# Attention's row maxima: two 48-row matmuls on the two 64-row halves of the array, in place of two 112-row matmuls

## The chip, the cores and the metric

The kernel runs on one core of a Trainium2 chip. The metric is device time in microseconds, from the first to the last instruction and what the device adds around them; lower is better. Times quoted here are the median of three runs.

## The reference, cut to what matters

The network is an attention block followed by a convolution block, all in float32. The part that matters here is the attention of layer 0, for 4 images of 2304 tokens and 8 heads of 48 channels:

```
q = q + local_q
attn = softmax(einsum('bhnd,bhmd->bhnm', q, k) * scale)
out = einsum('bhnm,bhmd->bhnd', attn, v)
```

Everything else (the two depthwise convolutions, the projections, the layer norms, the MLP with its global response norm) stays as it is.

## The kernel before, in words

Float32 products are made from float32r parts: a number is split into a rounded part (hi) and what is left (lo), and a product of two numbers is the sum of three matmuls, hi with hi, hi with lo, lo with hi. For the scores this is folded into the rows of the array. A head has 48 channels; `q` holds q's rounded part in rows 0 to 47 and q's low part in rows 64 to 111 (`KB = 64`); `k_hi` holds k's rounded part in both places; `k_lo` holds k's low part in both. Rows 48 to 63 are zero in `q`. One matmul over rows 0 to 111 (`MROW = 112`) with `k_hi` thus gives hi times hi plus lo times hi. Row 112 carries the negated row maximum of the query (ones in `k_hi`), so that the scores come out with the maximum subtracted.

The attention stage (`attend_stage`) walks over 32 heads (4 images by 8 heads). A head has 54 steps: 6 chunks of 384 queries by 9 pairs of key tiles of 128 keys. In one step TensorE does, in this order: four score matmuls of step n (`scores`, L995: two key tiles, each with `k_hi` and `k_lo`), two matmuls of one unit of maxima (`maxima`, L977), and four product matmuls of step n - 4 (`products`, L1009: e_hi and e_lo, two tiles each). Every sixth or so step adds a `combine` (L1017, three small matmuls that turn and normalise the output) or a `turn` (L1025, a transposition that makes a row of the maxima).

The maxima run ahead: a unit of maxima takes 128 queries as weights and two chunks of 384 keys as the moving operand, writes them into the two banks of `ps_m`, and VectorE reduces both over the keys (L915). There are 54 units per head too; unit u of head h is done 42 steps ahead of the step with the same number (`MAX_FROM = 12`), so 42 units of the first head run before any scores, spread over `ps_m` and the banks of the scores.

ScalarE takes the exponential of the scores (L883) and rounds it (L852); GpSimd (L842) and VectorE (L908) take turns at its low part. Order on each engine is the program's order; waits are semaphores. `maxima` waits for `mx_red` (the reduction before it has freed the banks) and, at unit 0 of a head, for `q_k_hi_in` (the head's q and k_hi have landed). SyncE's queue loads head g + 1 (`load`, L773 on) as soon as the scores of head g - 1 are done: k_hi, q_hi, k_hi, q_lo, then k_lo twice, then v. It also moves the row of maxima into row 112 of `q` and stores the output. For head 0 the loads are shared between SyncE's and ScalarE's queues.

The matmuls of the maxima before:

```python
for half in range(2):
    k0 = (2 * pair + half) * CHUNK
    last = pe.matmul(bank[:, half], q[0:MROW, par, t * P:(t + 1) * P],
                     k_hi[0:MROW, par, k0:k0 + CHUNK], start=True, stop=True)
last.then_inc(mx_done[u % 2], 1)
```

Of the kernel before, what the change touches and what calls it, by code (L numbers as in the profile page):

```python
# [16 lines left out]
P = 128  # L17
# [635 lines left out]
def attend_stage(nc, ident, q_in, k_in, v_in, out, nb=B):  # L653
# [27 lines left out]
    with ExitStack() as ctx:  # L681
        def sb(name, shape, dt=F32):
            return ctx.enter_context(nc.sbuf_tensor(f"a_{name}", shape, dt))
# [5 lines left out]
            return ctx.enter_context(nc.semaphore(f"a_{name}"))  # L689

        q = sb("q", [P, 2, N], F32R)
        k_hi = sb("k_hi", [P, 2, N], F32R)
        k_lo = sb("k_lo", [P, 2, N], F32R)
        v = sb("v", [P, 2, KT, ROW + 2], F32R)
# [74 lines left out]
        @block.sync  # L769
        def _(sp):  # L770
            def load(g):

                b, h = g // HEADS, g % HEADS  # L773
                sp.wait_ge(q_k_hi_in, g * 64)
                at_least(sp, s_done, (g - 1) * STEPS)
                if g == 1:
                    sp.wait_ge(made_dve, MADE)
                for first_row, src in ((0, qh_v), (KB, ql_v)):
                    sp.dma_start(f32(k_hi[first_row:first_row + HD, g % 2]), kh_v[b, h]).then_inc(q_k_hi_in, 16)
                    sp.dma_start(f32(q[first_row:first_row + HD, g % 2]), src[b, h]).then_inc(q_k_hi_in, 16)  # L780
                sp.wait_ge(k_lo_in, g * 32)
                if g == 1:
                    sp.wait_ge(made_k_lo, 4)
                for first_row in (0, KB):
                    sp.dma_start(f32(k_lo[first_row:first_row + HD, g % 2]), kl_v[b, h]).then_inc(k_lo_in, 16)
                sp.wait_ge(v_in_sem, g * 16)
                at_least(sp, o_done, (g - 1) * STEPS)
                sp.dma_start(f32(v[:, g % 2, :, 0:ROW]), v_v[b, h]).then_inc(v_in_sem, 16)

            sp.wait_ge(made_dve, 4)  # L790
            sp.dma_start(f32(k_hi[0:HD, 0]), kh_v[0, 0]).then_inc(q_k_hi_in, 16)
            sp.dma_start(f32(q[0:HD, 0]), qh_v[0, 0]).then_inc(q_k_hi_in, 16)
            sp.wait_ge(made_k_lo, 2)
            sp.dma_start(f32(k_lo[0:HD, 0]), kl_v[0, 0]).then_inc(k_lo_in, 16)
            sp.dma_start(f32(v[:, 0, :, 0:ROW]), v_v[0, 0]).then_inc(v_in_sem, 16)

            def row(h, half):
                sp.wait_ge(row_out, h * 2 + half + 1)
                sp.dma_start(f32(q[MROW:MROW + 1, h % 2, half * (N // 2):(half + 1) * (N // 2)]).rearrange(
                    "o (t p) -> o t p", p=P), mx_row[:, half]).then_inc(row_in[half], 16)  # L800

            def store(h, c):
                sp.wait_ge(o_made, h * NCH + c + 1)
                at_least(sp, stored, (h * NCH + c) * 16)
                sp.dma_start(out_v[h // HEADS, h % HEADS, c], o_tok[:, c % 2]).then_inc(stored, 16)

            row(0, 0)
            for h in range(NHEAD):
                if h + 1 < NHEAD:
                    load(h + 1)  # L810
                if h:
                    store(h - 1, NCH - 1)
                row(h, 1)
                for c in range(NCH - 1):
                    if c == 3 and h + 1 < NHEAD:
                        row(h + 1, 0)
                    store(h, c)
            store(NHEAD - 1, NCH - 1)
            sp.wait_ge(stored, NHEAD * NCH * 16)
# [136 lines left out]
        @block.tensor  # L956
        def _(pe):
            pe.wait_ge(made_pool, 3)
            pe.wait_ge(made_dve, MADE)
            pe.wait_ge(made_k_lo, 4)  # L960
            free = [None]

            def take_ps_x(sem_, count):
                if free[0] is not None:
                    at_least(pe, *free[0])
                free[0] = (sem_, count)

            def maxima(h, par, u):
                t, pair = divmod(u, NCH // 2)
                if u == 0:  # L970
                    pe.wait_ge(q_k_hi_in, (h + 1) * 64)
                held = u - 3 if isinstance(h, int) and h == 0 and u < AHEAD else u - 1
                at_least(pe, mx_red[held % 2], h * HALF + held // 2 + 1)
                bank = max_bank(h, u)
                for half in range(2):
                    k0 = (2 * pair + half) * CHUNK
                    last = pe.matmul(bank[:, half], q[0:MROW, par, t * P:(t + 1) * P],  # L977
                                     k_hi[0:MROW, par, k0:k0 + CHUNK], start=True, stop=True)
                last.then_inc(mx_done[u % 2], 1)

            def scores(h, par, n):
                c, r = divmod(n, PAIRS)
                cols = slice(c * CHUNK, (c + 1) * CHUNK)
                if n == 0:
                    pe.wait_ge(k_lo_in, (h + 1) * 32)
                if n in (0, HALF):
                    pe.wait_ge(row_in[n // HALF], (h + 1) * 16)
                at_least(pe, e_made, h * STEPS + n - 1)
                if isinstance(h, int) and h == 0 and n < 2:
                    for odd in range(2):  # L990
                        pe.wait_ge(mx_red[odd], AHEAD // 2)
                for t in range(2):
                    keys = slice((2 * r + t) * P, (2 * r + t + 1) * P)
                    for part in (k_hi, k_lo):
                        last = pe.matmul(ps_s[:, n % 2, t, 0:CHUNK], part[0:MROW + 1, par, keys], q[0:MROW + 1, par, cols],  # L995
                                         start=part is k_hi, stop=part is k_lo)
                last.then_inc(s_done, 1)

            def products(h, par, n):
                c, r = divmod(n, PAIRS)  # L1000
                if n == 0:
                    pe.wait_ge(v_in_sem, (h + 1) * 16)
                if r == 0:
                    at_least(pe, o_out, h * NCH + c)
                pe.wait_ge(e_hi_made, h * STEPS + n + 1)
                wait_lo(pe, h, n)
                for j, part in enumerate((e_hi, e_lo)):
                    for t in range(2):
                        last = pe.matmul(ps_o[0:ROW + 1, 0:CHUNK], v[:, par, 2 * r + t, 0:ROW + 1], part[:, slot(par, n), t],  # L1009
                                         start=r == 0 and j == 0 and t == 0, stop=r == PAIRS - 1 and j == 1 and t == 1)  # L1010
                last.then_inc(o_done, 1)

            def combine(h, c):
                take_ps_x(o_made, h * NCH + c + 1)
                pe.wait_ge(o_out, h * NCH + c + 1)
                for t in range(3):
                    last = pe.matmul(ps_x[:, t * (HD + 1):(t + 1) * (HD + 1)], o_t[:, c % 2, t * P:(t + 1) * P],  # L1017
                                     comb[:], start=True, stop=True)
                last.then_inc(comb_done, 1)

            def turn(h, par, half):

                take_ps_x(row_out, h * 2 + half + 1)
                pe.wait_ge(mx_fin, h * 2 + half + 1)
                pe.transpose(ps_x[0:HQ, 0:P], mx[:, par, half * HQ:(half + 1) * HQ], ident[:]).then_inc(row_turned, 1)  # L1025

            def body(h, par, main, prev, nxt):
                if prev:
                    free[0] = (o_made, (h - 1) * NCH + NCH - 1)
                for n in range(STEPS):  # L1030
                    if main:
                        scores(h, par, n)
                    unit = max_unit(h, par, n, main, nxt)
                    if unit is not None:
                        maxima(*unit)
                    if main and n in COMB_AT:
                        combine(h, COMB_AT[n])
                    if prev and n + STEPS in COMB_AT:
                        combine(h - 1, COMB_AT[n + STEPS])
                    if nxt and n == FOLD_0_AT + TURN_LAG:  # L1040
                        turn(h + 1, 1 - par, 0)
                    if main and n == FOLD_1_AT + TURN_LAG:
                        turn(h, par, 1)
                    if prev and n < LAG:
                        products(h - 1, 1 - par, n - LAG + STEPS)
                    if main and n >= LAG:
                        products(h, par, n - LAG)

            bodies(body, pe)
# [604 lines left out]
```

## Time and profile before

| what | value |
|---|---|
| median of 3 runs | 5624.83 us |
| lowest and highest run | 5623.9 and 5631.85 us |
| span of the profiled execution | 5616.7 us |
| PE busy in the span | 5384.7 us (96%) |
| ACT, DVE, POOL busy | 70%, 67%, 37% |
| granted TensorE clock, mean | 0.984 |

The profiled execution's own time is given as its span alone, from the first to the last instruction; the runs are some 8 us longer than this span. PE is TensorE's matmuls, PEld its weight loads, DVE is VectorE, ACT is ScalarE, POOL is GpSimd, SP is SyncE. A busy engine is one whose recorded instructions cover the time; matmuls overlap in the record, since the end of one is modelled and lies after the start of the next. The shares over the whole span are an average over seven stages, of which attention is the longest.

### The profile page before, as it was taken

Reading aid. Unit: us, or ns where it says so; the run is one execution under the profiler, and the core shown is the slowest. Engines: PE = TensorE matmul, PEld = TensorE weight load, DVE = VectorE, ACT = ScalarE, POOL = GpSimd, SP = SyncE. Lnnn points to the kernel's source line nnn. Section 1 sums busy time; section 2 is a strip of 40 time slices with the busy share of each in tenths; the row PEclk is TensorE's granted clock in tenths of the full one; section 3 lists DMA queues with packets and bytes.
Section 4 is the critical chain, followed back from the end, with each engine's and each line's share of the span. In section 5 each row is a group of like instructions: output and inputs, shape, how many; then the busy total and the mean of one; then the engine's idle time right before and its main releaser. Section 6 shows DMA issues by size and latency. Waiting matters only on the chain. (4 is left out here: it accounts for less than half of the span.)

```text
span 5616.7 us, 88790 instructions
## 1 busy us (share of the span) xinstructions
PE 5384.7 (96%) x31248; PEld 5133.8 (91%) x31248; DVE 3777.4 (67%) x5933; ACT 3918.6 (70%) x5629; POOL 2102.2 (37%) x1028
## 2 busy tenths in 40 slices
PE   7889989999999999999999999999897889999999
PEld 7879978999999999999999999999897878989898
DVE  4456657777777777777777777777554545655555
ACT  6755537888888888888888888888726754434353
POOL 0013324666666666666666666666500000000000
PEclk9999988999999999999999999999999999999999
DMA  4467852213131131312213122131185431111111
GB/s 133 126 175 252 263 193 49 36 31 56 31 56 31 35 52 30 56 31 39 48 31 56 31 43 44 31 56 31 31 274 145 127 75 30 52 34 47 39 39 47
DMA packets 516709, 419.25 MB, mean 75 GB/s; under 512 B 342896, under 2 KB 497200, under 8 KB 506672
## 3 DMA queue, kind: packets, MB, share of 16 engines
q1 hardware_dynamic: 488432, 379.21, 28.6%
q10 hardware_dynamic: 27840, 34.37, 1.8%
q8 instruction: 255, 4.18, 0.3%
q14 instruction: 182, 1.49, 0.1%
HBM read 252.72 MB, written 160.43 MB: 74 GB/s over the span
## 5 line engine op out<-in xcount | busy, mean ns | idle before, releaser
L842 POOL TENSOR_TENSOR a_e_lo<-a_e_full,a_e_hi 128x768 fp32r<-128x768 f32 x864 | 1942.4, 2248 | 1290.0 <-ACT a_e_hi L852 1290.0
L915 DVE TENSOR_REDUCE a_mx_part<-a_ps_m 128x2 f32<-128x768 f32 x1700 | 1627.7, 957 | 731.2 <-PE a_ps_m L977 717.9
L883 ACT ACTIVATE a_e_full<-a_ps_s 128x768 f32<-128x768 f32 x1728 | 1405.2, 813 | 462.9 <-PE a_ps_s L995 462.9
L852 ACT ACTIVATE a_e_hi<-a_e_full 128x768 fp32r<-128x768 f32 x1728 | 1450.3, 839 | 0.0
L995 PE MATMUL a_ps_s<-a_q,a_k_hi 113*128 113x384 f32 x3456 | 1170.6, 339 | 1.7 <-DVE a_mx_part L915 1.7
L995 PE MATMUL a_ps_s<-a_q,a_k_lo 113*128 113x384 f32 x3456 | 1167.8, 338 | 0.0
L1009 PE MATMUL a_ps_o<-a_e_hi,a_v 128*97 128x384 f32 x3456 | 916.2, 346 | 5.1 <-ACT a_o_t L858 3.8
L977 PE MATMUL a_ps_m<-a_k_hi,a_q 112*128 112x384 f32 x3400 | 881.3, 340 | 28.1 <-DMA a_q<-q_lo 27.4
L1009 PE MATMUL a_ps_o<-a_e_lo,a_v 128*97 128x384 f32 x3456 | 882.1, 336 | 0.0
L908 DVE TENSOR_TENSOR a_e_lo<-a_e_full,a_e_hi 128x768 fp32r<-128x768 f32 x864 | 825.0, 955 | 36.6 <-ACT a_e_hi L852 36.6
L995 PEld LDWEIGHTS a_ps_s<-a_q,a_k_hi 113*128 113x128 f32 x3456 | 650.0, 188 | 22.6 <-issue 2.2
L977 PEld LDWEIGHTS a_ps_m<-a_k_hi,a_q 112*128 112x128 f32 x3400 | 625.7, 190 | 36.2 <-issue 27.7
L995 PEld LDWEIGHTS a_ps_s<-a_q,a_k_lo 113*128 113x128 f32 x3456 | 653.9, 189 | 0.0
L1009 PEld LDWEIGHTS a_ps_o<-a_e_lo,a_v 128*97 128x97 f32 x3456 | 560.1, 162 | 43.1
L1009 PEld LDWEIGHTS a_ps_o<-a_e_hi,a_v 128*97 128x97 f32 x3456 | 530.2, 163 | 69.9 <-ACT a_o_t L858 38.6
L1345 ACT ACTIVATE m_h_hi<-m_hid 128x384 fp32r<-128x384 f32 x288 | 150.8, 525 | 328.4 <-DVE m_hid L1453 164.2
L250 DVE TENSOR_TENSOR c_x_lo<-c_x_raw,c_x_hi 128x288 fp32r<-128x288 f32 x192 | 135.3, 704 | 336.3 <-ACT c_x_hi L223 326.9
L1331 ACT ACTIVATE m_hid<-m_ps_h,m_par 128x384 f32<-128x384 f32 x288 | 165.2, 581 | 242.4 <-PE m_ps_h L1537 239.8
L1556 PE MATMUL m_ps_y<-m_h_hi,w_hi 128*128 128x384 f32 x864 | 302.7, 350 | 22.1 <-ACT m_h_hi L1345 9.1
L294 PE MATMUL c_acc<-c_x_hi,c_band_hi 128*128 128x336 f32 x1152 | 225.4, 332 | 101.2 <-issue 64.9
L208 ACT ACTIVATE c_res<-c_acc,c_shift,c_scale 128x336 f32<-128x336 f32 x192 | 190.3, 991 | 164.7 <-PE c_acc L294 164.3
L294 PEld LDWEIGHTS c_acc<-c_x_hi,c_band_hi 128*128 128x128 f32 x1152 | 182.2, 191 | 131.9 <-issue 116.8
(147 smaller groups left out, 7227.7 us busy)
## 6 DMA issues: line engine op xcount, KB each, us to landing
local<-c_res ACTq DMA_DIRECT2D x192, 168.0 KB, 2.3
v<-n_v SPq DMA_DIRECT2D x24, 1152.0 KB, 6.3
a_v<-v SPq DMA_DIRECT2D x32, 864.0 KB, 14.7
a_k_hi<-k_hi SPq DMA_DIRECT2D x63, 432.0 KB, 6.4
a_k_lo<-k_lo SPq DMA_DIRECT2D x63, 432.0 KB, 15.8
c_band_raw<-in_taps SPq DMA_DIRECT2D x768, 24.0 KB, 2.0
c_x_raw<-in_x_conv SPq DMA_DIRECT2D x96, 144.0 KB, 2.2
n_xc<-in_x SPq DMA_DIRECT2D x24, 576.0 KB, 6.4
```

The costliest lines, as they stand in the source:

```text
L208: act.activation(res[:, k].rearrange("p b r w -> p w r b"), acc[:, k, 0:nb * (RB + 1) * WB].rearrange("p (w r b) -> p w r b", r=RB + 1, b= ...
L294: last = pe.matmul(acc[:, k, 0:nb * (RB + 1) * WB], mat[:, k, (1 - o) * 3 + 2 - e].rearrange("p c s -> p (c s)"), x[:, k, e:e + WB, o:o + ...
L842: pool.tensor_tensor(e_lo[:, e], e_full[:, e], f32(e_hi[:, e]), ALU.subtract).then_inc(lo_pool, 1)
L852: act.activation(e_hi[:, slot(par, n)], e_full[:, slot(par, n)], ACT.Copy).then_inc(e_hi_made, 1)
L883: act.activation(e_full[:, slot(par, n)], ps_s[:, n % 2, :, 0:CHUNK], ACT.Exp, scale=float(HD) ** -0.5).then_inc(e_made, 1)
L908: dve.tensor_tensor(e_lo[:, e], e_full[:, e], f32(e_hi[:, e]), ALU.subtract).then_inc(lo_dve, 1)
L915: dve.tensor_reduce(mx_part[:, par, t, 2 * pair:2 * pair + 2], max_bank(h, u), AX.X, ALU.max).then_inc(mx_red[u % 2], 1)
L977: last = pe.matmul(bank[:, half], q[0:MROW, par, t * P:(t + 1) * P], k_hi[0:MROW, par, k0:k0 + CHUNK], start=True, stop=True)
L995: last = pe.matmul(ps_s[:, n % 2, t, 0:CHUNK], part[0:MROW + 1, par, keys], q[0:MROW + 1, par, cols], start=part is k_hi, stop=part is k_lo)
L1009: last = pe.matmul(ps_o[0:ROW + 1, 0:CHUNK], v[:, par, 2 * r + t, 0:ROW + 1], part[:, slot(par, n), t], start=r == 0 and j == 0 and t == 0 ...
L1331: act.activation(hid[:, f, c * CHUNK:(c + 1) * CHUNK], ps_h[:, f % 3, 0:CHUNK], ACT.Gelu, bias=par[:, 0, f:f + 1]).then_inc(h_made, 1)
L1556: last = pe.matmul(ps_y[:, m, 0:CHUNK], wp[:, f, m * P:(m + 1) * P], hp[:, n % 2], start=f == 0 and j == 0, stop=f == FT - 1 and j == 2)
```

## The change

The maxima need no exactness: the maximum is subtracted before the exponential and cancels in the softmax. So after the change they come from the rounded q and the rounded k alone, 48 rows. A second copy of the rounded q, `q_again`, is loaded into rows 64 to 111 of a new tile; the first chunk of keys of a unit uses rows 0 to 47 of `q` and `k_hi`, the second chunk uses rows 64 to 111 of `q_again` and `k_hi`. The two matmuls thus lie on the two 64-row halves of the array. One more load a head is issued (after q_lo, ahead of k_lo), and head 0's is on SyncE's queue; the counts of `q_k_hi_in` go from 64 to 80 a head.

```diff
         q = sb("q", [P, 2, N], F32R)
+        q_again = sb("q_again", [P, 2, N], F32R)
...
-                sp.wait_ge(q_k_hi_in, g * 64)
+                sp.wait_ge(q_k_hi_in, g * 80)
...
                     sp.dma_start(f32(q[first_row:first_row + HD, g % 2]), src[b, h]).then_inc(q_k_hi_in, 16)
+                sp.dma_start(f32(q_again[KB:KB + HD, g % 2]), qh_v[b, h]).then_inc(q_k_hi_in, 16)
...
             sp.dma_start(f32(q[0:HD, 0]), qh_v[0, 0]).then_inc(q_k_hi_in, 16)
+            sp.dma_start(f32(q_again[KB:KB + HD, 0]), qh_v[0, 0]).then_inc(q_k_hi_in, 16)
...
                 if u == 0:
-                    pe.wait_ge(q_k_hi_in, (h + 1) * 64)
+                    pe.wait_ge(q_k_hi_in, (h + 1) * 80)
...
-                for half in range(2):
+                for half, (q_part, row) in enumerate(((q, 0), (q_again, KB))):
                     k0 = (2 * pair + half) * CHUNK
-                    last = pe.matmul(bank[:, half], q[0:MROW, par, t * P:(t + 1) * P],
-                                     k_hi[0:MROW, par, k0:k0 + CHUNK], start=True, stop=True)
+                    last = pe.matmul(bank[:, half], q_part[row:row + HD, par, t * P:(t + 1) * P],
+                                     k_hi[row:row + HD, par, k0:k0 + CHUNK], start=True, stop=True)
```

## Rows read from the trace of the kernel before

**Rows 1.** The page, part 1: busy time, share of the span, instructions.
```profile
PE 5384.7 (96%) x31248; PEld 5133.8 (91%) x31248; DVE 3777.4 (67%) x5933; ACT 3918.6 (70%) x5629; POOL 2102.2 (37%) x1028
```
**Rows 2.** View by windows, in attention: stretch, length, busy time by engine, granted clock, DMA.
```profile
core 0: us, PE busy (x) PEld busy (x) DVE busy (x) ACT busy (x) POOL busy (x), PEclk, DMA share, GB/s
...
2000.00:3980.00 1980.00, 1980.00 (x11478) 1899.90 (x11477) 1516.67 (x1887) 1694.62 (x2303) 1210.45 (x536) 1.00 0.23 40
```
**Rows 3.** List by line and form, PE: busy us, mean ns, idle before.
```profile
L995 PE MATMUL a_ps_s<-a_q,a_k_hi 113*128 113x384 f32 x3456 | 1170.6, 339 | 1.7 <-DVE a_mx_part L915 1.7
...
L977 PE MATMUL a_ps_m<-a_k_hi,a_q 112*128 112x384 f32 x3400 | 881.3, 340 | 28.1 <-DMA a_q<-q_lo 27.4 <-DVE a_mx_part L915 0.7
...
L977 PE MATMUL a_ps_s<-a_k_hi,a_q 112*128 112x384 f32 x56 | 26.0, 600 | 0.0
```
**Rows 4.** The same list for weight loads.
```profile
L977 PEld LDWEIGHTS a_ps_m<-a_k_hi,a_q 112*128 112x128 f32 x3400 | 625.7, 190 | 36.2 <-issue 27.7 <-DVE a_mx_part L915 6.4
...
L1025 PEld LDWEIGHTS a_ps_x<-ident,a_mx 128*9 128x9 f32 x64 | 5.7, 89 | 0.0
```
**Rows 5.** Timeline of a steady stretch: start us, length us, engine, line.
```profile
1999.52 0.96 DVE L915 TENSOR_REDUCE a_mx_part<-a_ps_m 128x2 f32<-128x768 f32 x1 [0.79 <-PE a_ps_m L977]
...
2000.40 0.95 DVE L908 TENSOR_TENSOR a_e_lo<-a_e_full,a_e_hi 128x768 fp32r<-128x768 f32 x1
2000.55 0.33 PE L995 MATMUL a_ps_s<-a_q,a_k_lo 113*128 113x384 f32 x1
2000.55 0.36 PEld L977 LDWEIGHTS a_ps_m<-a_k_hi,a_q 112*128 112x128 f32 x2
2000.72 0.51 PE L977 MATMUL a_ps_m<-a_k_hi,a_q 112*128 112x384 f32 x2
...
2001.26 0.96 DVE L915 TENSOR_REDUCE a_mx_part<-a_ps_m 128x2 f32<-128x768 f32 x1
...
2002.46 0.51 PE L977 MATMUL a_ps_m<-a_k_hi,a_q 112*128 112x384 f32 x2
...
2003.01 0.96 DVE L915 TENSOR_REDUCE a_mx_part<-a_ps_m 128x2 f32<-128x768 f32 x1 [0.79 <-PE a_ps_m L977]
```
**Rows 6.** Timeline of PE around one turn.
```profile
1945.54 0.51 PE L977 MATMUL a_ps_m<-a_k_hi,a_q 112*128 112x384 f32 x2
1945.89 0.27 PE L1025 MATMUL a_ps_x<-ident,a_mx 128*9 128x128 f32 x1
...
1946.36 0.51 PE L1009 MATMUL a_ps_o<-a_e_lo,a_v 128*97 128x384 f32 x2
```
**Rows 7.** Timeline of PE in the MLP stage, around three transpositions of 128 columns.
```profile
4589.93 0.68 PE L1537 MATMUL m_ps_h<-m_x_lo,w_hi 128*128 128x384 f32 x3
4590.45 0.49 PE L1516 MATMUL m_ps_ln<-ident,m_hid 128*128 128x128 f32 x3
4590.70 0.77 PE L1537 MATMUL m_ps_h<-m_x_hi,w_hi 128*128 128x384 f32 x3
```
**Rows 8.** Who waited for whom, 880 to 3980 us: total us, times, longest.
```profile
DVE a_mx_part L915 <- PE a_ps_m L977: 706.2, 872, 1.0
...
PEld a_ps_o L1009 <- ACT a_o_t L858: 33.2, 155, 0.2
```
**Rows 9.** Timeline of PE after a stall, in head 0.
```profile
872.96 0.61 PE L977 MATMUL a_ps_m<-a_k_hi,a_q 112*128 112x384 f32 x2 [0.33 <-DVE a_mx_part L915]
873.41 0.34 PE L995 MATMUL a_ps_s<-a_q,a_k_hi 113*128 113x384 f32 x1
```
**Rows 10.** q's loads: one head's issue and landing; the first maxima after; head 0's.
```profile
L780 SPq DMA_DIRECT2D a_q<-q_lo x1: 422/422/422, 1963.8 to 1963.8; - x1
...
DMA to landing us min/median/max: 8.3/10.6/12.9
...
1985.83 0.51 PE L977 MATMUL a_ps_m<-a_k_hi,a_q 112*128 112x384 f32 x2
...
815.90 0.33 SPq L791 DMA_DIRECT2D a_k_hi<-k_hi  x1
...
828.18 0.98 PE L977 MATMUL a_ps_m<-a_k_hi,a_q 112*128 112x384 f32 x2 [27.45 <-DMA a_q<-q_lo]
```

## The prediction

> **What bounds the kernel now.** I first read the page's busy shares: PE 96%, every other engine 70% or less [rows 1]. A share over the span mixes stages, so I next cut out the attention stage, which the change touches alone, with the view by windows: from 2000 to 3980 us PE is busy in every microsecond, with the clock granted at 1.00; ACT stands at 86%, DVE at 77%, POOL at 61% [rows 2]. That stretch of steady attention alone is over a third of the span. The list by line and form then says what PE does there: five groups of 384-column matmuls, 3456 each, four of them for scores and products (one stands for them here) and one for the maxima (3400 into a_ps_m, 56 into a_ps_s), recorded at some 340 ns [rows 3]. The recorded length is not what one costs. The timeline shows that: matmuls start 0.17 to 0.18 us apart, and from one maxima pair to the next, 2000.72 to 2002.46, is 1.74 us, ten slots of 0.175 [rows 5]. The waits, read last, show who has room: DVE waits for PE, 706 us in all, and the only engine that PE waits for in that stage is ACT, 33 us at its loads [rows 8]. So PE's slots set the end, and a slot taken out of a step comes off the time until another engine has no idle left.
>
> **How often.** 32 heads of 54 units are 1728 pairs. The first 42 run ahead of head 0 with nothing beside them, paced by DVE: 28 of those are the 56 matmuls into a_ps_s, and 14 of the 1700 pairs into a_ps_m. That leaves 1686 pairs that stand between scores and products [rows 3].
>
> **The maxima pair.** It keeps its 384 columns and its 128-column weights; it loses only rows. A 113-row, a 112-row and a 128-row matmul all take the same slot [rows 5, 6], so 48 rows alone save nothing. Whatever is saved comes from the two halves running side by side. The trace has no two matmuls side by side, so I bound it. Below: no overlap, the pair stays at 0.35 us. Above: full overlap, the pair takes one slot and 0.175 us go. Between them stands the second half's weight load. In the steady step a load starts as the matmul ahead of it starts: the two loads of the maxima are at 2000.55 and 0.17 later, which are the starts of the last score and of the first maxima [rows 5]. If that order holds, the second half's load starts with the first half's matmul. What does it take? 128 columns are recorded at 190 ns, 9 columns at 89: 0.85 ns a column, so 128 columns stream in 0.11 us and the rest is latency [rows 4]; three transpositions behind one another, each with a 128-column load, also stand 0.11 apart ((0.49 - 0.27) / 2, with the 0.27 that the turn's transposition is recorded at) [rows 6, 7]. The second half then starts 0.11 after the first, and the next full matmul one slot after that: 0.285 in place of 0.35. I take this, 0.065 us saved a pair, because it is the only order of load and matmul that any row shows; 0 and 0.175 stay for the range.
>
> **The change of shape.** Each step now goes from the whole array to its halves and back, twice 1686 switches. The nearest row is the turn, a transposition that uses 9 of 128 columns, with whole-array matmuls on both sides. It starts 0.35 after the maxima pair, the usual two slots, and the second pair of products follows 0.47 after it, where two slots are 0.35: the turn costs 0.12 [rows 6]. Transpositions over all 128 columns cost 0.11 each: three of them move the next matmul by 0.25 and stretch its group from 0.68 to 0.77 [rows 7]. So going into that corner and out costs 0.01 at most, which is my lower bound and the value I take. The corner is one of columns, though, and the change's is one of rows, where the matmul ahead still uses the same rows. The upper bound of one switch is a full stop: the tail of a matmul beyond its slot, 0.34 - 0.175 = 0.16 [rows 3], and a weight load that nothing covers, 0.10 (a pair after a stall takes 0.45 to the next matmul, not 0.35 [rows 9]).
>
> The Trainium skill's page "TensorEngine Tiling (Array Packing)", Tiling Modes (Key Properties), speaks against the change here: it says that changing the tiling mode, as opposed to the tile, drains TensorE. The turn's row does not show a stop of that kind. By that rule the estimate of the time is that of the drain rival below.
>
> **Who takes over.** The next maxima pair needs the one bank pair a_ps_m back: reduction starts 0.55 after the pair (2002.46 to 2003.01), lasts 0.96, so the bank returns 1.51 after a step of 1.74 [rows 5]: 0.23 of cover. A shorter pair brings the reduction forward by as much as the step shrinks, so the cover stays. Every second step DVE also has a low part of 0.95 ahead of the reduction (back-to-back pace 0.87 each): reduction, low part, reduction start 1.74 apart, against a step of 1.675, so that one is 0.07 late and eats into 0.23. At full overlap the step is 1.565, and 0.17 of 0.23 is eaten. ACT at 86% goes to 89%, or 95% at full overlap [rows 2]. None of them takes over at my forecast.
>
> **The added load.** One more 432 KB a head on SP's queue, behind q_lo and ahead of k_lo and v. q's loads land 8.3 to 12.9 us after issue; the last is issued at 1963.8, so is in by 1976.7, and PE reaches the next head's first maxima at 1985.83 [rows 10]. At the four loads' pace, under 3.5 us for one, it is in by 1980.2, with 5 us of cover (4 when steps shorten). k_lo and v, now 3 us later, are wanted only by the next head's scores, which come after its maxima. Cost: nothing. Without that cover it would be at most those 3 us for each of 31 heads, some 100 us. Only at the start is it bare: the first loads are issued at 815.9 and PE starts at 828.18, 12.3 us for four loads that share the queues with k_lo and v [rows 10]; one more is 2 to 3 us, once.
>
> **Sum.** 1686 x 0.065 = 110 us less, 2.5 us more: 107 us off. The profiled execution spans 5616.7 us; the runs' median is 5624.83, 8 us more, which the change leaves alone. On the median: 5517 us, 1.9% faster. With slips of 0.02 us a pair either way (34 us) that case spans 5480 to 5555.
>
> **The rivals.** *Full overlap.* Both loads are made behind the last score and the halves start together: 1686 x 0.175 = 295 off, 5332; with DVE's odd step and ACT at 95% giving some back, 5332 to 5400, say 5350. For it: the second half's load touches rows that the first half's matmul leaves alone, so nothing but the order holds it back. Against: no load in the trace starts before the matmul ahead of it.
>
> The Trainium skill's "TensorE: Matmul & The Clock Gate", Part 3 (What overlaps and what doesn't), would put it here: packed matmuls on different row groups start about 4 ns apart, and loads are pulled ahead. By that the estimate is 1686 x 0.171 = 288 off.
>
> *Drain (the other side).* Place: before the first half and before the next whole-array matmul. Price: 0.16 a switch when only the tail must leave, 0.26 when the load also stands bare. Two switches are 0.32 to 0.52, against 0.065 to 0.175 saved: 0.145 to 0.455 lost a pair, 245 to 770 us. It decides from 0.033 a switch at my saving, from 0.088 at full overlap. Time: 5870 to 6395; the near end is likelier, since loads have started early in every steady row, so 5980. For it: the matmul ahead still streams through those rows. Against: the turn.
>
> *No overlap.* The halves queue up like any two matmuls: 0.35 as before, plus the first load: 5627. For it: every matmul in the trace keeps its own slot.
>
> **How the numbers follow.** My forecast 0.36, full overlap 0.22, drain 0.32, no overlap 0.10. About 0.2% (11 us) is what a measurement can tell from no change. The first two are faster; 0.02 of the forecast's share may end within 0.2% if small switches eat the saving. No overlap is same, and a drain close to its break-even adds 0.01: faster 0.56, same 0.12, slower 0.32. The range begins at full overlap, 5330; at the top, half of the drain's 0.32 lies above 5980, and that is what I leave out: 5330 to 5980. It is wide because the one price that decides, the switch of rows, stands in no row.
>
> **What would show it.** In the profile after: the two maxima matmuls of a step 0.11 apart (0 to 0.02: full overlap; 0.17: none), the next matmul one slot after the second, and pair to pair 1.675 in steady steps. A drain would show as a gap of 0.16 or more between the last score and the first maxima and again before the first product, with the loads of both no longer at the start of the matmul ahead. PE waiting for DVE's reductions in every second step would say that I mis-sized DVE; a wait on q's load at a head's first maxima, that I mis-sized the load. I am wrong outright if a switch costs over 0.033 us.

## The result, and the profile after

The changed kernel took 5918.19 us (median of 4 runs, 5913.61 to 5920.21) against 5625.34 us before: 1.0516 times as long, 95% interval 1.0501 to 1.0531. It is 5% slower where 1.9% faster was forecast. The profiled execution spans 5915.4 us, 299 us more than the one before. The ratios here and below leave out runs more than 1.5% above the fastest of the same kernel, which concerns two of the ten of one experiment (e2: 5739 and 5833 us).

TensorE is still the engine that never stops. First the page's busy shares, then the same stretch as in [rows 2], by windows:

```profile
PE 5667.4 (96%) x31248; PEld 4742.3 (80%) x31248; DVE 3819.4 (65%) x5933; ACT 3940.0 (67%) x5629; POOL 2120.3 (36%) x1028
```
```profile
2000.00:3980.00 1980.00, 1980.00 (x10508) 1515.96 (x10507) 1412.85 (x1727) 1563.67 (x2110) 1118.45 (x491) 1.00 0.25 41
```

Busy time hides the loss: PE is "busy" for all of the 1980 us, as before, at the same clock of 1.00, but it gets through 10508 instructions where it did 11478. The weight loads tell more: PEld fell from 1900 to 1516 us busy. The list by line and form says whose records grew (against [rows 3]):

```profile
L1012 PE MATMUL a_ps_o<-a_e_hi,a_v 128*97 128x384 f32 x3456 | 1016.4, 375 | 5.1 <-ACT a_o_t L861 3.8 <-POOL a_e_lo L845 1.3
...
L980 PE MATMUL a_ps_m<-a_k_hi,a_q 48*128 48x384 f32 x1700 | 748.4, 440 | 35.3 <-DMA a_q_again<-q_hi 32.9 <-DVE a_mx_part L918 2.4
L980 PE MATMUL a_ps_m<-a_k_hi,a_q_again 48*128 48x384 f32 x1700 | 746.1, 439 | 0.0
```

A maxima matmul is recorded at 0.44 us in place of 0.34, and the products right behind at 0.375 on the mean. PE's timeline of one steady step, to be read against [rows 5], shows where it goes:

```profile
2001.39 0.34 PE L998 MATMUL a_ps_s<-a_q,a_k_lo 113*128 113x384 f32 x1
2001.66 0.44 PE L980 MATMUL a_ps_m<-a_k_hi,a_q 48*128 48x384 f32 x1
2001.66 0.44 PE L980 MATMUL a_ps_m<-a_k_hi,a_q_again 48*128 48x384 f32 x1
2002.03 0.60 PE L1012 MATMUL a_ps_o<-a_e_hi,a_v 128*97 128x384 f32 x2
2002.46 0.51 PE L1012 MATMUL a_ps_o<-a_e_lo,a_v 128*97 128x384 f32 x2
...
2003.61 0.44 PE L980 MATMUL a_ps_m<-a_k_hi,a_q 48*128 48x384 f32 x1
```

The two halves start together: the overlap is complete. But from maxima to maxima the step is now 1.95 us, not 1.74. From the last score to the halves it takes 0.27 where a slot is 0.175: 0.09 lost. From the halves to the first product 0.37: 0.19 lost, 0.10 of it in the halves' longer record. The second product starts 0.26 after the first (0.60 - 0.34), not 0.17: 0.09 more. Together 0.37, against one slot of 0.175 won. The loads, in the same stretch, explain both the 0.10 and the last 0.09:

```profile
2001.22 0.19 PEld L998 LDWEIGHTS a_ps_s<-a_q,a_k_lo 113*128 113x128 f32 x1
2001.65 0.18 PEld L980 LDWEIGHTS a_ps_m<-a_k_hi,a_q 48*128 48x128 f32 x1 [0.25 <-issue]
2001.66 0.18 PEld L980 LDWEIGHTS a_ps_m<-a_k_hi,a_q_again 48*128 48x128 f32 x1
2002.03 0.24 PEld L1012 LDWEIGHTS a_ps_o<-a_e_hi,a_v 128*97 128x97 f32 x2 [0.18 <-issue]
```

Before, the maxima's first load started as the last score started (2000.55 in [rows 5]). Now it starts 0.26 after that start, in the same moment as its own matmul, which then has to sit it out, and so does the first product's load, at 2002.03. The two loads of the halves start within 0.01 of each other. Who waits for whom, 880 to 4200 us, shows the same from the queue's side. Under "issue" stands time in which nothing that the profile shows is waited for; before the change the maxima had no such row in this stage, and the products 7.1 us:

```profile
PEld a_ps_m L980 <- issue: 411.4, 1643, 0.4
PEld a_ps_o L1012 <- issue: 257.3, 1401, 0.3
```

The 1686 pairs cost (0.37 - 0.175) x 1686 = 329 us by this step. 299 were measured, 5 of them at the start (below). Most of the rest is a wait that the kernel before had. In 186 of its steps, where the products of a new chunk of queries begin, their load was late, mostly for ScalarE to empty the bank (155 of them are the ACT row of [rows 8]), as here:

```profile
2004.63 0.25 PEld L1009 LDWEIGHTS a_ps_o<-a_e_hi,a_v 128*97 128x97 f32 x2 [0.21 <-ACT a_o_t L858]
```

These steps took some 1.89 us where the median was 1.755; after the change they take 1.95 like the others, so about 26 us less are lost. The combine and the turn explain little: a step with a combine lost 0.21 us in the mean, one with a turn 0.11.

### The profile page after: what moved, and what is told of

Same layout as the page of the kernel before. It is cut to its first block and busy times, and to the rows that moved or that the text cites. A ratio compares the mean times of both kernels' runs of the same rounds, so it can differ in the third digit from the quotient of the medians.

```text
span 5915.4 us, 88822 instructions
## 1 busy us (share of the span) xinstructions
PE 5667.4 (96%) x31248; PEld 4742.3 (80%) x31248; DVE 3819.4 (65%) x5933; ACT 3940.0 (67%) x5629; POOL 2120.3 (36%) x1028
## 5 line engine op out<-in xcount | busy, mean ns | idle before, releaser
L1012 PE MATMUL a_ps_o<-a_e_hi,a_v 128*97 128x384 f32 x3456 | 1016.4, 375 | 5.1 <-ACT a_o_t L861 3.8
L980 PE MATMUL a_ps_m<-a_k_hi,a_q 48*128 48x384 f32 x1700 | 748.4, 440 | 35.3 <-DMA a_q_again<-q_hi 32.9
L980 PE MATMUL a_ps_m<-a_k_hi,a_q_again 48*128 48x384 f32 x1700 | 746.1, 439 | 0.0
L980 PEld LDWEIGHTS a_ps_m<-a_k_hi,a_q 48*128 48x128 f32 x1700 | 312.8, 184 | 463.8 <-issue 454.5
L1012 PEld LDWEIGHTS a_ps_o<-a_e_hi,a_v 128*97 128x97 f32 x3456 | 430.1, 162 | 271.6 <-issue 265.5
L980 PEld LDWEIGHTS a_ps_m<-a_k_hi,a_q_again 48*128 48x128 f32 x1700 | 312.6, 184 | 0.0
```

Of the source, the lines that this page charges most:

```text
L980: last = pe.matmul(bank[:, half], q_part[row:row + HD, par, t * P:(t + 1) * P], k_hi[row:row + HD, par, k0:k0 + CHUNK], start=True, stop=True)
```

## The experiments

Theory A: each change between whole array and halves costs some 0.18 us, half of it a wait for the matmul ahead, half a weight load that nothing covers; the overlap itself is complete and worth 0.175. Theory B: the halves run at no price for the change, but stretch each other while side by side (0.44 recorded in place of 0.34). Each kernel was compared with the kernel before on the same chip.

| run | us | ratio to before, 95% interval |
|---|---|---|
| e1, one half only, 64 rows | 6228.41 | 1.1061 (1.1043 to 1.1080) |
| e2, 65 rows | 5638.72 | 1.0017 (1.0001 to 1.0033) |
| e3, each pair twice | 6219.29 | 1.1046 (1.1030 to 1.1063) |
| e4, scores on halves too | 5687.92 | 1.0101 (1.0086 to 1.0116) |
| e5, two steps a change | 5623.26 | 0.9995 (0.9985 to 1.0004) |
| e6, order of e5, whole array | 5673.35 | 1.0086 (1.0069 to 1.0103) |
| e7, e5 with one unit of two whole | 5603.24 | 0.9965 (0.9952 to 0.9977) |
| e8, every other unit on halves | 5757.36 | 1.0239 (1.0223 to 1.0255) |
| e9, e7 with the maxima later | 5627.77 | 1.0004 (0.9995 to 1.0013) |

**e1 and e2: 64 rows, 65 rows.** Both matmuls of a unit on the same rows, no overlap; the two kernels differ by one row.

```diff
-                for half, (q_part, row) in enumerate(((q, 0), (q_again, KB))):
+                for half in range(2):
...
-                    last = pe.matmul(bank[:, half], q_part[row:row + HD, par, t * P:(t + 1) * P],
-                                     k_hi[row:row + HD, par, k0:k0 + CHUNK], start=True, stop=True)
+                    last = pe.matmul(bank[:, half], q[0:64, par, t * P:(t + 1) * P],
+                                     k_hi[0:64, par, k0:k0 + CHUNK], start=True, stop=True)
```

e1 has 0:64 as shown, e2 has 0:65 in both places.

> Both maxima matmuls of a unit use rows 0 to 63 of q and k_hi, the lower half alone, one behind the other; the added load stays. Theory A (the change of rows is the cost: on the way into the half and on the way out the engine waits some 0.09 us and then makes a weight load that nothing covers, 0.09 us; overlap gives 0.175 back): the overlap is gone and both switches stay, so 1686 x 0.175 = 295 us above the changed kernel, about 6210 us. Theory B (no price for the switch; two halves side by side stretch each other, 0.44 us recorded in place of 0.34): nothing is side by side here, so about the kernel before, 5627 us.

> The same with one row more: both maxima matmuls use rows 0 to 64, so they reach past the half; the added load stays. Theory A, if the switch is one between half and whole array: no switch, loads start again with the matmul ahead, the pair takes its two slots, and only the added load of head 0 is left: 5625 to 5630 us. If instead few rows, or the added load, were the cost, it would be near the changed kernel's 5918 us. Theory B: 5627 us, as with 64 rows.

PE's timeline, e1 and then e2:

```profile
2001.80 0.34 PE L998 MATMUL a_ps_s<-a_q,a_k_lo 113*128 113x384 f32 x1
2002.07 0.61 PE L980 MATMUL a_ps_m<-a_k_hi,a_q 64*128 64x384 f32 x2
2002.61 0.59 PE L1012 MATMUL a_ps_o<-a_e_hi,a_v 128*97 128x384 f32 x2
```
```profile
2001.84 0.34 PE L998 MATMUL a_ps_s<-a_q,a_k_lo 113*128 113x384 f32 x1
2002.01 0.51 PE L980 MATMUL a_ps_m<-a_k_hi,a_q 65*128 65x384 f32 x2
2002.37 0.51 PE L1012 MATMUL a_ps_o<-a_e_hi,a_v 128*97 128x384 f32 x2
```

One row is worth 590 us. With 64 rows the entry is 0.27 again and the exit stretched, though nothing is side by side; with 65 rows every start is one slot from the next, as before the change. So the price hangs on whether the matmul reaches past the first 64 rows, and not on overlap, on few rows or on the added load. Theory B is out. e2's median lies 9 us above what I expected; its profiled run lost more than that in its first two heads (last section). e1 also prices the overlap by its absence: (6228 - 5918) / 1686 = 0.18, one slot.

**e3: each pair twice.**

```diff
-                for half, (q_part, row) in enumerate(((q, 0), (q_again, KB))):
+                for half, (q_part, row) in tuple(enumerate(((q, 0), (q_again, KB)))) * 2:
```

> The changed kernel with each pair of half matmuls issued twice in a row, the second time with the same operands into the same banks, so the result is the same. Theory A: the second pair is in the same shape of array as the first, no further switch; it costs one slot, 0.175 us, if its two loads are covered by the first pair, 1728 x 0.175 = 295 us: about 6215 us; up to 0.28 us a pair (6400 us) if the two loads follow one another. Theory B: another 0.365 us a pair, about 6545 us.

```profile
2001.68 0.34 PE L998 MATMUL a_ps_s<-a_q,a_k_lo 113*128 113x384 f32 x1
2001.95 0.44 PE L980 MATMUL a_ps_m<-a_k_hi,a_q 48*128 48x384 f32 x1
...
2002.23 0.34 PE L980 MATMUL a_ps_m<-a_k_hi,a_q 48*128 48x384 f32 x1
2002.23 0.34 PE L980 MATMUL a_ps_m<-a_k_hi,a_q_again 48*128 48x384 f32 x1
2002.50 0.59 PE L1012 MATMUL a_ps_o<-a_e_hi,a_v 128*97 128x384 f32 x2
```

6219 us where 6215 were expected. The second pair is recorded at 0.34 again: its two loads are covered by the first pair. The first pair's extra 0.10 is thus its bare load (2002.23 - 2001.95 = 0.28 = 0.10 + 0.175), and the exit's wait is 2002.50 - 2002.23 - 0.175 = 0.09.

**e8: every other unit on the halves**, the others in the old 112-row form.

```diff
+                    if u % 2 == 0:
+                        q_part = q
+                    rows = slice(row, row + HD) if u % 2 else slice(0, MROW)
...
```

> The changed kernel with every second unit of maxima in its old 112-row form, so half as many changes of shape. Theory A: half of the loss, 843 x 0.174 = 147 us over the kernel before, plus the load at the start: about 5775 us. If the loss came from something that the halves set going once (the clock, the queue of loads, the phase of two engines), it would not halve: near 5918 or near 5630 us.

134 us over the kernel before, where the changed kernel is 293 over: 46% for half of the changes. The loss goes with their number. It is 18 us below the 5775 us that I had worked out: the wait for ScalarE no longer lengthens any of the 186 steps, where half of them would have been half of the effect (13 us), and the first maxima of the profiled run come as early as before the change (828.7 against 828.2 us).

**e4: the scores on the halves too.** One key tile on each half, three accumulating matmuls each.

```diff
-                    for part in (k_hi, k_lo):
-                        last = pe.matmul(ps_s[:, n % 2, t, 0:CHUNK], part[0:MROW + 1, par, keys], q[0:MROW + 1, par, cols],
+                lower = ((k_hi, q, HD), (k_hi, q_again, HD + 1), (k_lo, q, HD))
+                upper = ((k_hi, q_again, HD), (k_hi, q, HD + 1), (k_lo, q_again, HD))
+                for j, parts in enumerate(zip(lower, upper)):
+                    for t, (k_part, q_part, rows) in enumerate(parts):
...
```

> The scores go onto the halves too: one key tile on rows 0 to 48, the other on rows 64 to 112, three pairs side by side (hi with hi, hi with low and the maximum, low with hi) in place of four whole-array matmuls; the product low with low, which the whole-array form adds, is left out. Scores and maxima are then four pairs behind one another in one shape, the products stay four whole-array matmuls, with the same two switches a step as in the changed kernel. One more load and one more row of maxima a head. Theory A: eight slots and two switches, 8 x 0.175 + 0.36 = 1.76 us a step against ten slots before: 5630 to 5670 us. Theory B: four pairs of 0.365 and four slots, 2.16 us a step: about 6350 us.

```profile
2001.46 0.44 PE L1003 MATMUL a_ps_s<-a_q,a_k_hi 48*128 48x384 f32 x1
...
2001.75 0.34 PE L1003 MATMUL a_ps_s<-a_q,a_k_hi 49*128 49x384 f32 x1
2001.92 0.33 PE L1003 MATMUL a_ps_s<-a_q,a_k_lo 48*128 48x384 f32 x1
...
2002.09 0.34 PE L983 MATMUL a_ps_m<-a_k_hi,a_q 48*128 48x384 f32 x1
...
2002.37 0.60 PE L1017 MATMUL a_ps_o<-a_e_hi,a_v 128*97 128x384 f32 x2
...
2003.25 0.44 PE L1003 MATMUL a_ps_s<-a_q,a_k_hi 48*128 48x384 f32 x1
```

230 us better than the changed kernel with the same two changes a step, since the four slots of the scores became three pairs, each a slot from the next. The step is 1.79 us (1.775 in the median); I had 1.76, and the kernel comes out 18 us above the expected range. Some 16 of these come from the clock in head 0: it was granted at 0.50, the lower of its two levels (1.2 GHz), until some 922 us, and the last twelve steps before that took 3.1 us and more. In the changed kernel it rose at some 886 us, in the kernel before at some 871; why so late in e4 is open. By windows, e4:

```profile
880.00:918.00 38.00, 38.00 (x150) 25.92 (x148) 18.45 (x22) 17.73 (x25) 13.22 (x7) 0.50 0.31 50
```

At the full clock, one visit to the halves that saves two slots (0.35) just misses its price (0.37).

**e5 and e6: two steps share one visit.** TensorE does maxima n, scores n and n + 1, maxima n + 1, then the products of both steps; e5 with the halves of e4, e6 with the whole-array matmuls of the kernel before.

```diff
-                for n in range(STEPS):
-                    if main:
-                        scores(h, par, n)
+                for at in range(0, STEPS, 2):
+                    both = (at, at + 1)
+                    units = [max_unit(h, par, n, main, nxt) for n in both]
+                    if units[0] is not None:
+                        maxima(*units[0])
+                    if main:
+                        for n in both:
+                            scores(h, par, n)
+                    if units[1] is not None:
+                        maxima(*units[1])
...
```

> Scores and maxima on the halves as before, and TensorE's order changed so that two steps share one change of shape: maxima of step n, scores of n and n + 1, maxima of n + 1 on the halves, then the products of both steps on the whole array (VectorE's and ScalarE's order adjusted to it). The product low with low is left out of the scores. Theory A: two switches for two steps, 16 slots and 0.36 us against 20 slots: 0.34 us less for two steps if nothing else waits; the second maxima wait some 0.15 to 0.2 us for the banks, and three of a head's six chunks end inside a pair of steps, where the next products wait about 0.7 us for ScalarE to empty the bank: (0.34 - 0.18) x 864 - 96 x 0.7 = 70 us below the kernel before, about 5560 us, range 5480 to 5640. If the loss were not tied to the number of switches, it would stay above e4's 5688 us, since only waits are added.

> The kernel before, whole-array matmuls throughout and no half anywhere, with the order of e5: maxima, scores of two steps, maxima, products of two steps. It prices the order by itself. Theory A: no switch to save, so only the order's waits: 96 waits of 0.7 us for the emptied bank, and little for the maxima, since eight whole-array slots of 0.175 lie between the two (1.4 us against 1.38 needed): 5640 to 5720 us. If e5 gained by its order and not by fewer switches, this one would gain too and lie below 5600 us.

The order alone costs 47 us (e6, as expected: PE waits 52 us for ScalarE at the products); with it, half as many changes as in e4 bring the time back to the kernel before (e5, in the upper part of its range). PE's timeline of e5, with one reduction of VectorE:

```profile
2002.34 0.44 PE L986 MATMUL a_ps_m<-a_k_hi,a_q 48*128 48x384 f32 x1
...
2002.82 0.96 DVE L921 TENSOR_REDUCE a_mx_part<-a_ps_m 128x2 f32<-128x768 f32 x1
...
2003.50 0.33 PE L1006 MATMUL a_ps_s<-a_q,a_k_lo 48*128 48x384 f32 x1
...
2003.84 0.44 PE L986 MATMUL a_ps_m<-a_k_hi,a_q 48*128 48x384 f32 x1
...
2004.21 0.59 PE L1020 MATMUL a_ps_o<-a_e_hi,a_v 128*97 128x384 f32 x2
...
2005.77 0.44 PE L986 MATMUL a_ps_m<-a_k_hi,a_q 48*128 48x384 f32 x1
```

Two steps take 3.43 us. 16 slots are 2.80 and the visit 0.36; the rest, 0.27, is the second maxima at 2003.84: they come 0.17 late, since VectorE empties the banks until 2003.78, and their load is bare too (0.44 again), which I had not counted.

**e7 and e9: the second maxima on the whole array**, ahead of the products (e7), or behind the first product (e9). The cut shows e7's difference from e5; where `cut` holds, e7 too puts them behind the products of the first step.

```diff
-                    if units[1] is not None:
-                        maxima(*units[1])
+                    cut = main and at >= LAG and (at + 1 - LAG) % PAIRS == 0
+                    if units[1] is not None and not cut:
+                        maxima(*units[1], whole=main or prev)
...
```

> e5 with the second maxima of a pair of steps moved to the whole array: the maxima of step n and the scores of two steps on the halves, then the maxima of step n + 1 in their 112-row form and the products of two steps on the whole array. Where a chunk of queries ends between the two products, the whole-array maxima stand between them and cover part of that wait. Theory A: 17 slots and 0.36 us for two steps against 20 slots, no wait for the maxima's banks (1.5 us lie between the first and the second, 1.8 between the second and the next): 0.165 x 864 = 143 us, less 96 waits of 0.4 us, plus 5 us of loads: about 5525 us, range 5480 to 5590. If a switch were dearer with scores around it than e4 showed, or the wait of e5 only moves, it stays at 5600 to 5630 us.

> e7 with the whole-array maxima one matmul later: behind the first product of the pair of steps, so that the reduction before them has ended when they come (e7 makes them wait 0.07 us at 2002.87, and their load stands bare). Theory A, with DVE's reduction as the only other wait: 0.05 to 0.07 us less for two steps, 864 x 0.06 = 52 us below e7's 5603 us, about 5550 us. If the next maxima on the halves then wait for the second reduction instead, which now ends 0.2 us later, nothing is gained: 5595 to 5615 us.

e7 is the one version that beats both kernels, 0.35% faster than before (0.23% to 0.48%), but 78 us short of what I worked out. PE's timeline, with one reduction of VectorE:

```profile
2001.37 0.44 PE L989 MATMUL a_ps_m<-a_k_hi,a_q 48*128 48x384 f32 x1
...
2001.85 0.96 DVE L921 TENSOR_REDUCE a_mx_part<-a_ps_m 128x2 f32<-128x768 f32 x1
...
2002.53 0.33 PE L1009 MATMUL a_ps_s<-a_q,a_k_lo 48*128 48x384 f32 x1
...
2002.87 0.62 PE L989 MATMUL a_ps_m<-a_k_hi,a_q 112*128 112x384 f32 x2
...
2004.79 0.44 PE L989 MATMUL a_ps_m<-a_k_hi,a_q 48*128 48x384 f32 x1
```

3.42 us for two steps, not 3.335: the whole-array maxima still come late (0.34 behind the last score, with 0.27 the price of a bare exit). e9 meant to win that. In most pairs of steps it does; in others it loses more, and it ends 24 us behind e7, above both of the times that I had given for it. An ordinary pair of steps in e9, and then one in which VectorE also normalises an output:

```profile
2003.39 0.44 PE L989 MATMUL a_ps_m<-a_k_hi,a_q 48*128 48x384 f32 x1
...
2006.80 0.44 PE L989 MATMUL a_ps_m<-a_k_hi,a_q 48*128 48x384 f32 x1
```
```profile
2014.20 0.44 PE L989 MATMUL a_ps_m<-a_k_hi,a_q 48*128 48x384 f32 x1
...
2014.83 0.17 DVE L936 RECIPROCAL a_r_sum<-a_ps_x 128x3 f32<-128x3 f32 x1
...
2015.04 0.31 DVE L939 TENSOR_TENSOR a_o_tok<-a_ps_x,a_r_sum 128x144 f32<-128x144 f32 x1
...
2015.26 0.95 DVE L921 TENSOR_REDUCE a_mx_part<-a_ps_m 128x2 f32<-128x768 f32 x1
...
2016.26 0.62 PE L989 MATMUL a_ps_m<-a_k_hi,a_q 112*128 112x384 f32 x2 [0.22 <-DVE a_mx_part L921]
...
2018.05 0.44 PE L989 MATMUL a_ps_m<-a_k_hi,a_q 48*128 48x384 f32 x1
```

The ordinary pair takes 3.41 us; over the trace the median of 344 such pairs is 3.40, where e7's is 3.45. In 186 others VectorE's two small instructions stand in front of the reduction, which then begins 1.06 after its maxima, where e7's begins 0.48 after (2001.37 to 2001.85). PE waits for it, and the pair takes 3.85 (2014.20 to 2018.05). In e7 these two instructions fall into the pairs of steps that hold a combine; those are 0.16 shorter in e9, which does not make up for it. So in these pairs the one pair of banks for the maxima sets the pace.

## Why the prediction was wrong, step by step

**What bounds the kernel:** right. PE set the end before and after the change, and no wait for another engine took its place.

**How often:** right. 294 us over 1686 pairs are 0.174 a pair; e3 scales with the pairs as counted, and e8, with half of them, has 46% of the loss.

**The maxima pair:** wrong in size. I took 0.065 us saved, because every load in the rows starts with the matmul ahead of it. That order held for loads into the same rows. Into rows that the other half leaves alone, the load did not wait: both start within 0.01 us, and the pair takes one slot. e1 gives 0.18 for it and e3 0.17. The full-overlap rival had this step right. Its page of the Trainium skill, "TensorE: Matmul & The Clock Gate", Part 3, has packed matmuls on different row groups start about 4 ns apart, and agrees on this point with the trace: the halves start 0.00 to 0.01 us apart, and the loads with them.

**The change of shape:** this is the step that failed. I took 0.01 us at most, from the turn, and with it the saving stood almost whole. Measured: 0.37 for both changes of a step. The turn changes the columns in use; the maxima change the rows, and e2 against e1 shows that the price begins where a matmul no longer reaches past the first 64 rows. I had written that the corner was one of columns and kept its price all the same. The upper bound, 0.26 a change, did hold it, but its parts were off: the wait is 0.09, not the 0.16 of the recorded tail (those ends are modelled), and the bare load of 0.09 to 0.10, which I thought the less likely part, is there in nearly every step (1643 times at the maxima). The gap of 0.16 or more that I had named as the sign of a drain came out at 0.09. The Trainium skill's "TensorEngine Tiling (Array Packing)", Tiling Modes (Key Properties), which says that a change of the mode drains TensorE, agrees with the trace: 0.09 of wait and a load that cannot start early, at each change.

**Who takes over:** right that nobody does in the changed kernel, though the step grew there, so that the cover of 0.23 at the banks was not drawn on. Where e5, e7 and e9 drew on it, the banks became the limit.

**The added load:** right that it is hidden in the steady heads (no wait on it there). At the start it cost more than 2.5 us: PE's wait for its first operands went from 27.4 to 32.9 us, 5.5 more (31.3 to 33.6 in all kernels with one or two more loads, 27.0 in e6, which has none).

**The rivals and the range:** the outcome is the drain rival, at 0.32, which gave 5870 to 6395 with 5980 as its time; 5918 lies near its near end, since the overlap is complete while the changes are dear. A change costs some 0.185 us, twice the 0.088 from which the drain decides at full overlap. The range of 5330 to 5980 held the time, on the other side of the forecast. Two of its figures do not follow from its terms: 5980 stands without a sum, and with the 0.01 that a drain close to break-even adds, same comes to 0.13 and slower to 0.31.

## What to carry to other kernels

A matmul on half of the rows is not just a smaller matmul: going in and coming out costs some 0.36 us here, and each pair side by side gives back one slot of 0.175, so a visit pays only from the third slot saved on, and work of that shape belongs together. Price a switch by a row of the same kind, and when the only row is of another kind, weigh the bound above as heavily as the bound below. Busy time does not show such a loss; the distance from one matmul's start to the next, and the loads' starts beside it, do.

## What the runs showed that was not expected

In e2's profiled execution the first head took 24 us longer than in the kernel before (124.7 against 100.3 us from its first score to the next head's), and the second 9 us (108.6 against 99.6). The low parts on VectorE and on GpSimd in the first head, e2 and then the kernel before, with the shortest, median and longest record in ns:

```profile
L911 DVE TENSOR_TENSOR a_e_lo<-a_e_full,a_e_hi x22: 1499/2225/2611, 879.6 to 976.7; 128x768 fp32r<-128x768 f32 x22
```
```profile
L845 POOL TENSOR_TENSOR a_e_lo<-a_e_full,a_e_hi x23: 1822/1838/1856, 875.5 to 976.5; 128x768 fp32r<-128x768 f32 x23
```
```profile
L908 DVE TENSOR_TENSOR a_e_lo<-a_e_full,a_e_hi x28: 946/948/951, 874.5 to 973.6; 128x768 fp32r<-128x768 f32 x28
```
```profile
L842 POOL TENSOR_TENSOR a_e_lo<-a_e_full,a_e_hi x29: 1835/2266/2577, 871.1 to 973.9; 128x768 fp32r<-128x768 f32 x29
```

The same instruction on the same shape took 2.2 us on VectorE instead of 0.95, and PE then waited for VectorE's reductions. GpSimd's low part ran beside it in both kernels, and was the shorter in e2 (1.84 against 2.27). The traces show what goes with this: which of the two starts first. In e2, 49 of the 55 low parts of VectorE that started behind GpSimd's took over 1.2 us, and none of the 807 that started ahead of it took more than 0.95; in the kernel before it was 14 of 20 and none of 842. The long ones all end 0.81 to 0.82 us after GpSimd's has ended, as if they had waited for it. From the third head on, e2's heads take 99.6 to 99.9 us as before. What sets the order, and whether reversing it alone would undo the loss, was not tested. The 33 us of the two heads are about what this run (5660 us) lies above e2's fastest (5625), and the same may be why e2's other runs spread, which is not shown.
